# A turned up product in the last sparse layer, and expert answers gathered by choice instead of scattered

## The diff under test

In the second sparse part the weights become the stationary operand and the tokens the moving one, so the up product leaves units on the partitions: 48 products of 128 columns instead of 12 of 512. The units need no transpose; the bias becomes one column per unit block, broadcast over the slots, made once by eight small transposes, and its 39 broadcast loads go. In the first sparse part SyncE stores each answer tile in slot order (with the weight loads woven between), and GpSimd gathers the answers by choice with indirect DMAs, eight for the first lot and 24 adding ones for the others.

```diff
 # SyncE, first sparse part
-            for q in range(EARLY):
+            for q in range(STAGES):
                 early_load(q)
-            for b, landed in enumerate(scattered):
-                sp.wait_ge(landed, ...)
-            for half, landed in enumerate((y_in[0], y_second)):
-                for k in range(TOP1):
-                    lo = k * TOKENS + half * 2 * P
-                    sp.dma_start(y_stage[:, k, 2 * half:2 * half + 2], y_d[lo:lo + 2 * P]...).then_inc(landed, 16)
+            for t in range(SLOT_TILES):
+                sp.wait_ge(g_y, t + 1)
+                sp.dma_start(y_d[t * P:(t + 1) * P], glu_y[:, t % Y_RING]).then_inc(answers_stored[t % Y_RING], 16)
+                while early < EARLY and piece_tiles[...] <= t + 1:
+                    early_load(early)
+                    early += 1
 # GpSimd
-            for t in range(SLOT_TILES):
-                if t + 7 < SLOT_TILES:
-                    fetch(0, t + 7)
-                pool.wait_ge(g_y, t + 1)
-                pool.indirect_dma_start(out=y_d, out_offset=...dest[:, t:t + 1]..., in_=glu_y[:, t % Y_RING], ...)
-            for k in range(TOP1):
-                for g in range(1, LOTS):
-                    if k:
-                        pool.wait_ge(y_in[g], 16 * k)
-                    pool.dma_start(X[:, g * LOT:(g + 1) * LOT, :], y_d[...], accum_op=ALU.add).then_inc(y_in[g], 16)
+            for t in range(7, SLOT_TILES):
+                fetch(0, t)
+            for b, landed in enumerate(answers_stored):
+                pool.wait_ge(landed, ...)
+            for t in range(LOT):
+                for k in range(TOP1):
+                    pool.indirect_dma_start(out=y_stage[:, k, t], in_=y_d, in_offset=...slot[:, k, t:t + 1]...)
+            for g in range(1, LOTS):
+                for k in range(TOP1):
+                    if k:
+                        pool.wait_ge(y_in[g], 16 * LOT)
+                    for t in range(g * LOT, (g + 1) * LOT):
+                        pool.indirect_dma_start(out=X[:, t, :], in_=y_d, in_offset=...slot[:, k, t:t + 1]..., compute_op=ALU.add)
 # SyncE, second sparse part: bias_load (39 loads of 512 KB) gone; one load of b1 (8 x 1024)
 # ScalarE, VectorE: high and low parts read h instead of the transposed units
-                act.wait_ge(g_hT, SLOT_TILES + t + 1)
+                act.wait_ge(g_h, SLOT_TILES + t + 1)
 # VectorE
-                nc.vector.scalar_tensor_tensor(out=h[:, b, :], in0=ps[...], scalar=unscale[:, 0:1], in1=bias_rows[:, b], ...)
+                nc.vector.scalar_tensor_tensor(out=h[:, b, :]..., in0=ps[...], scalar=unscale[:, 0:1],
+                                               in1=at(bias_T, e).unsqueeze(2).broadcast_to((P, HCD, P)), ...)
 # TensorE
-                for half in range(2):
-                    cols = slice(512 * half, 512 * half + 512)
+                for j in range(HCD):
+                    out = ps[:, 2 * b + j // 4, j % 4 * P:(j % 4 + 1) * P]
+                    units = slice(j * P, (j + 1) * P)
                     for k in range(KC):
-                        ins = parts(ps[:, 2 * b + half, :], x16T[:, b, 0, k, :], x16T[:, b, 1, k, :], w[:, 0, k, cols], w[:, 1, k, cols], ...)
+                        ins = parts(out, w[:, 0, k, units], w[:, 1, k, units], x16T[:, b, 0, k, :], x16T[:, b, 1, k, :], ...)
-            def wide_units_T(t):
-                ...
-                transposed(5, h[:, t % 2], HCD).then_inc(g_hT, 1)
```

More of the change, by code:

```diff
@@ L110, in token_mixers @@
         comb_d = nc.dram_tensor("weights_by_expert", (E0, TOKENS), F32, kind="Internal").ap()
-        y_d = nc.dram_tensor("answers_by_choice", (TOP1 * TOKENS + SLOT_TILES * P, C), F32, kind="Internal").ap()
+        y_d = nc.dram_tensor("answers_by_choice", (SLOT_TILES * P, C), F32, kind="Internal").ap()
         X = sb("X", [P, TILES, C])
@@ L233, in token_mixers @@
         st = sb("st", [P, TILES, 6])
+        bias_T = st[:].rearrange("p t s -> p (t s)")[:, 0:E1 * HCD].rearrange("p (e j) -> p e j", e=E1)
         mean = sb("mean", [P, TILES])
@@ L250, in token_mixers @@
         ybuf = sb("ybuf", [P, 2, C])
-        bias_rows = X[:].rearrange("p t c -> p (t c)")[:, 0:2 * FD].rearrange("p (b n) -> p b n", b=2)
+        bias_rows = X[:].rearrange("p t c -> p (t c)")[0:E1, 0:FD]
         def row_buffers(words):
@@ L327, in token_mixers @@
         token = sb("token", [P, SLOT_TILES], I32)
-        dest = sb("dest", [P, SLOT_TILES], I32)
         slot_gate = sb("slot_gate", [P, SLOT_TILES])
@@ L394, in token_mixers @@
         tokens_ok = [sem(f"tokens_ok{i}") for i in range(2)]
-        dest_ok = sem("dest_ok")
         r_done = [sem(f"r_done{i}") for i in range(2)]
@@ L399, in token_mixers @@
         g_high = sem("g_high"); g_low = sem("g_low"); g_down = sem("g_down"); g_y = sem("g_y")
-        scattered = [sem(f"scattered{b}") for b in range(Y_RING)]
+        answers_stored = [sem(f"answers_stored{b}") for b in range(Y_RING)]
         added = sem("added")
@@ L405, in token_mixers @@
         out_stored = sem("out_stored")
-        bias_in = [sem(f"bias_in{b}") for b in range(2)]
+        bias_in = sem("bias_in")
+        bias_back = sem("bias_back")
         def row_tile(m):
@@ L542, in _ @@
             sp.wait_ge(raw_done, 2 * GLU_PIECES + LOOKS)
-            for q in range(EARLY):
+            for q in range(STAGES):
                 early_load(q)
-            for b, landed in enumerate(scattered):
-                sp.wait_ge(landed, 16 * ((SLOT_TILES - b + Y_RING - 1) // Y_RING))
-            for half, landed in enumerate((y_in[0], y_second)):
-                for k in range(TOP1):
-                    lo = k * TOKENS + half * 2 * P
-                    sp.dma_start(y_stage[:, k, 2 * half:2 * half + 2], y_d[lo:lo + 2 * P].rearrange("(t p) c -> p t c", p=P)).then_inc(landed, 16)
+            piece_tiles = [t for t in range(2, SLOT_TILES) if t % 3 != 2]
+            early = STAGES
+            for t in range(SLOT_TILES):
+                sp.wait_ge(g_y, t + 1)
+                sp.dma_start(y_d[t * P:(t + 1) * P], glu_y[:, t % Y_RING]).then_inc(answers_stored[t % Y_RING], 16)
+                while early < EARLY and piece_tiles[early - (STAGES if early < STAGED else 1)] <= t + 1:
+                    early_load(early)
+                    early += 1
+            while early < EARLY:
+                early_load(early)
+                early += 1
             def out_store(g):
@@ L567, in _ @@
                 if m % HCD == 3 and m > HCD:
-                    if m // HCD == LOTS - 1:
-                        sp.wait_ge(out_stored, 32)
+                    if m // HCD == 2:
+                        sp.wait_ge(out_stored, 16)
+                        sp.dma_start(bias_rows, b1_d[0:E1]).then_inc(bias_in, 16)
                     out_store(m // HCD - 1)
[L571 to L580, removed]
             out_store(LOTS - 1)
-            for t in range(2, SLOT_TILES):
-                bias_load(t)
             sp.wait_ge(added, 16 * SLOT_TILES)
@@ L683, in _ @@
                 fetch(0, t)
-            pool.wait_ge(dest_ok, 1)
-            for t in range(SLOT_TILES):
-                if t + 7 < SLOT_TILES:
-                    fetch(0, t + 7)
-                pool.wait_ge(g_y, t + 1)
-                pool.indirect_dma_start(out=y_d, out_offset=bass.IndirectOffsetOnAxis(ap=dest[:, t:t + 1], axis=0),
-                                        in_=glu_y[:, t % Y_RING], in_offset=None).then_inc(scattered[t % Y_RING], 16)
-            for b, landed in enumerate(scattered):
-                pool.wait_ge(landed, 16 * ((SLOT_TILES - b + Y_RING - 1) // Y_RING))
-            for k in range(TOP1):
-                for g in range(1, LOTS):
+            for t in range(7, SLOT_TILES):
+                fetch(0, t)
+            for b, landed in enumerate(answers_stored):
+                pool.wait_ge(landed, 16 * ((SLOT_TILES - b + Y_RING - 1) // Y_RING))
+            for t in range(LOT):
+                for k in range(TOP1):
+                    pool.indirect_dma_start(out=y_stage[:, k, t], out_offset=None, in_=y_d,
+                                            in_offset=bass.IndirectOffsetOnAxis(ap=slot[:, k, t:t + 1], axis=0)).then_inc(y_in[0] if t < LOT // 2 else y_second, 16)
+            for g in range(1, LOTS):
+                for k in range(TOP1):
                     if k:
-                        pool.wait_ge(y_in[g], 16 * k)
-                    pool.dma_start(X[:, g * LOT:(g + 1) * LOT, :], y_d[k * TOKENS + g * WIDE:k * TOKENS + (g + 1) * WIDE].rearrange("(t p) c -> p t c", p=P),
-                                   accum_op=ALU.add).then_inc(y_in[g], 16)
+                        pool.wait_ge(y_in[g], 16 * LOT)
+                    for t in range(g * LOT, (g + 1) * LOT):
+                        pool.indirect_dma_start(out=X[:, t, :], out_offset=None, in_=y_d,
```

(47 more changed lines are left out.)

## What the kernel has to compute

```python
def _L1_conv_ref(...):              # "first sparse part"
    ...
    rw, sel = jax.lax.top_k(probs, 2)
    ...
    for e in range(8):
        h = gelu(x @ w1[e].T, approximate=False) * (x @ w3[e].T)   # 256 units
        out = out + combine[:, e:e + 1] * (h @ w2[e].T)

def _L1_ffn_ref(...):               # shared expert, then "second sparse part"
    ...
    hs = gelu(x @ Ws1.T + bs1)      # 1024 units
    acc = hs @ Ws2.T + bs2
    h = gelu(einsum('btd,efd->btef', x, W1) + b1)     # 1024 units, two experts per token
    y = einsum('btef,edf->bted', h, W2) + b2
    acc = acc + einsum('bted,bte->btd', y, gates)
    return SCALE * acc
```

## Baseline

| what | before |
|---|---|
| median of 3 runs | 1094.7 us (1093.26 to 1097.23) |
| the profiled execution | 1093.14 us, span 1091.4 us |
| PE / DVE / ACT / POOL busy | 931.5 / 690.0 / 458.0 / 368.3 us |
| second sparse part, 827 to 1067 us | PE busy 238.62 of 240, DVE 121.37, ACT 76.23, POOL 88.66; clock 0.99 |
| between the parts, 678 to 703 us | PE busy 5.28 of 25, POOL 7.92; clock 0.50; DMA 223 GB/s |
| scatter of an answer tile in the first sparse part (L689) | 39 times, 0.99 us median on GpSimd |
| fetch of a tile's rows in the second sparse part (L675, at 952.80) | 0.99 us on GpSimd, after 0.30 us of issue |
| a weight load in the page's groups (L1713 PEld) | mean 100 ns |
| adding scatter in the second sparse part (L720) | 39 times, mean 1.585 us on GpSimd |

### One profiled run, no edit

The page is one execution under the profiler, slowest core; times in us unless marked ns, Lnnn a source line. Parts: engine busy times, 40 slices in busy tenths (PEclk is TensorE's granted clock), DMA queues, the critical chain, the costliest instruction groups (busy, mean ns, idle before and its releaser), DMA issues.

```text
span 1091.4 us, 19734 instructions
## 1 busy us (share of the span) xinstructions
PE 931.5 (85%) x6751; PEld 604.9 (55%) x6751; DVE 690.0 (63%) x1386; ACT 458.0 (42%) x685; POOL 368.3 (34%) x335
## 2 busy tenths in 40 slices
PE   3695799899999999999268885499787999999995
PEld 3452365565666566566245553267454777777773
DVE  6967466568568767965767765488774545454542
ACT  2323565533464333332247674377532333333331
POOL 5610122233333333332047775100031344334432
PEclk9765899999999999999779998599979999999998
DMA  7600311166366776661216754932133544454441
GB/s 251 201 1 1 75 58 54 61 185 203 112 187 195 203 198 211 190 181 43 97 59 207 222 185 122 221 86 90 58 97 98 132 120 119 123 135 120 118 115 20
DMA packets 71247, 140.56 MB, mean 129 GB/s; under 512 B 10819, under 2 KB 36600, under 8 KB 71155
## 3 DMA queue, kind: packets, MB, share of 16 engines
q1 hardware_dynamic: 56755, 115.70, 34.5%
q0 software_dynamic: 14400, 23.60, 10.4%
HBM read 122.36 MB, written 16.91 MB: 128 GB/s over the span
## 4 chain that ended last, share of the span: by engine, by line
PE 43%; issue 28%; POOL 12%; DVE 10%; DMA 4%; ACT 3%; POOLq 0%; SPq 0%; ACTq 0%; DVEq 0%
POOL h L668 12%; PE ps L1713 10%; PE ps L1714 10%; PE ps L1715 9%; PE ps L1708 4%; PE ps L1767 2%; PE ps L1970 2%; PE ps L1768 1%; DVE R L1479 1%; PE ps L2065 1%; PE ps L2063 1%; PE ps L2064 1%; DVE hT L1585 1%; DVE st L1041 1%; DMA R<-answers_by_choice 1%
## 5 line engine op out<-in xcount | busy, mean ns | idle before, releaser
L668 POOL TENSOR_TENSOR h<-h,R 128x512 f32<-128x512 f32 x96 | 127.5, 1328 | 334.5 <-ACT h L810 273.2
L1713 PE MATMUL ps<-R 128*128 128x512 f16 (+1 forms) x448 | 155.7, 360 | 23.7 <-DVE X L1100 9.4
L1714 PE MATMUL ps<-R 128*128 128x512 f16 (+1 forms) x448 | 155.6, 359 | 0.0
L1715 PE MATMUL ps<-R 128*128 128x512 f16 (+1 forms) x448 | 155.4, 359 | 0.0
L1246 DVE TENSOR_TENSOR h<-ps,h 128x512 f32<-128x512 f32 x96 | 66.2, 690 | 119.3 <-POOL h L668 119.0
L816 ACT ACTIVATE hT<-h 128x512 f16<-128x512 f32 x96 | 60.4, 630 | 177.4 <-DVE h L1246 171.5
L994 ACT ACTIVATE h<-h 128x1024 f32<-128x1024 f32 x39 | 41.2, 1057 | 175.1 <-DVE h L1686 175.1
L720 POOL DMA_INDIRECT out_tokens<-ybuf,token x39 | 61.8, 1585 | 153.6 <-DVE ybuf L1676 147.4
L1713 PE MATMUL ps<-R,hT 128*128 x390 | 106.4, 273 | 2.0 <-DVE h L1542 1.1
L1713 PE MATMUL ps<-R,xcur 128*128 x234 | 89.8, 384 | 21.0 <-issue 16.0
L1841 PE MATMUL ps<-R,hT 128*128 128x256 f16 x384 | 104.7, 273 | 2.5 <-DVE hT L1250 2.5
(11 more groups left out here) (327 smaller groups left out, 1988.8 us busy)
## 6 DMA issues: line engine op xcount, KB each, us to landing
R<-weights_by_expert SPq DMA_DIRECT2D x192, 128.0 KB, 3.6
R<-in_w SPq DMA_DIRECT2D x46, 512.0 KB, 3.9
spare<-in_w SPq DMA_DIRECT2D x42, 512.0 KB, 4.2
X<-in_b SPq DMA_DIRECT2D x39, 512.0 KB, 3.9
R<-in_wgu SPq DMA_DIRECT2D x32, 192.0 KB, 5.5
R<-in_wd SPq DMA_DIRECT2D x8, 384.0 KB, 5.4
X<-answers_by_choice POOLq DMA_DIRECT2D x6, 512.0 KB, 10.7
X<-in_x SPq DMA_DIRECT2D x4, 512.0 KB, 6.1
```

The lines of the kernel that those rows point to most:

```text
L668: pool.tensor_tensor(s_gate[:, b], s_gate[:, b], combs[:, n % RING], ALU.mult).then_inc(m_comb, 1)
L1713: nc.tensor.matmul(out, a_hi, w_hi, start=start, stop=False)
L1714: nc.tensor.matmul(out, a_hi, w_lo, start=False, stop=False)
L1715: return nc.tensor.matmul(out, a_lo, w_hi, start=False, stop=stop)
```

## Measured

Slower: a run takes 8.0% more time than it did.

The changed kernel takes 1182.37 us (median of 4 runs, 1180.69 to 1184.44); the kernel before, in runs beside it, 1094.57 us. The ratio is 1.080, 95% interval 1.077 to 1.083: the kernel became 8% slower, where 2.3% faster was forecast.

The account below looks back on a forecast made before the run. The prediction took TensorE to bound the second sparse part. From 1094.7 us it took 32 for shorter tiles and 1 for the tail, then added 4 for gathers and 3 for VectorE waits: about 1069 us, range 1060 to 1081.

Parts of the forecast that it names:

- TensorE is the bound in the second sparse part, 6.42 us a tile.: Second sparse part, kernel before: an unbroken string of matmuls on TensorE, one slot tile following the other after 6.42 us.
- A weight load hides behind 128 columns, 48 products take 2.64 us, a tile 5.6 us.: Up product, second sparse part: 36 more loads cost nothing, 48 products take 2.64 us, a tile 5.6 us, 0.83 less.
- the term 48 x 0.055 = 2.64 us: Turned up product: 48 products of 128 columns at 0.055 us each, the pace of the f16 transposes.
- the forecast's 32 us over 39 tiles: Second sparse part: each tile 0.83 us shorter, a saving of 32 us over 39 tiles.
- The strongest way to the other side is that short products with register-addressed weights take 0.10 us each through loading, 1153 us.: Rival, second sparse part: loading holds the products; 48 take 4.8 us, a tile 7.75, the kernel 1153; slower had chance 0.05.
- The chance of 0.05: Whole kernel: the chance given to it becoming slower; faster had 0.93, within 0.3% 0.02.
- Scatters leaving GpSimd in the first sparse part gain nothing.: First sparse part: taking the scatters off GpSimd saves no time, as TensorE sets the pace there.
- Some 4 us more before the first lot, 3 us for the third lot's additions.: Before the shared steps: eight gathers add about 4 us to the chain; VectorE may wait 3 us for the third lot.
- The sum of 7 us: Between the first layer's sparse part and the shared steps: the two added costs, 4 us and 3 us, together.

## Review

### Why the prediction was wrong

The main cause: the turned up product puts 32 register sums per tile into TensorE's instruction stream, and the stream, not the array, then sets the pace of the short products. With the weights at a fixed address, all 48 products and 48 weight loads kept, the kernel took 1090.97 us instead of 1182.37; with the turned part put alone into the kernel before it took 1157.95 us instead of 1091.31 in runs beside it, so 66.6 of the 88 us come from it. (The sums cost 91 us; the turned product, with fewer transposes, gave some 27 back.) The rest comes from the first sparse part: some 17 us from weight pieces issued late, some 10 us from the gathers.

- "TensorE is the bound in the second sparse part, 6.42 us a tile." Right for the kernel before, though 6.42 is one tile and the mean was 6.32. In the changed kernel TensorE is still the bound, but in another sense: the array waits for its own stream.
- "A weight load hides behind 128 columns, 48 products take 2.64 us, a tile 5.6 us." As to the loads this was right to 0.04 us: with fixed addresses the up product took 2.68 us, and the mean distance of the answers was 5.64 us, 0.68 less than before, or 27 of the forecast's 32 us over 39 tiles. The step that failed is the inference from loads to the product as a whole, the term 48 x 0.055 = 2.64 us. The products taken as a measure (the Gram products at 0.029 us, the transposes at 0.055) read fixed addresses. The weights of the turned product are chosen by a register, each slice needs a sum ahead of its load, and nothing in the forecast had a price for it. Measured: 4.26 us for the up product, of which 32 sums at 0.124 us account for 3.97, and a mean of 7.97 us a tile instead of 5.6.
- The size of that price stands in the trace: the register sums start 0.124 us apart, with one, two or three pairs of load and product between them. The array needs 0.17 us for three products of 128 columns. With two sums, 0.248 us, they take 0.25. With the low parts of the weights at a fixed address, which leaves one sum, they take 0.17, and the kernel took 1104.86 us (one run). The old up product had two sums to three products of 512 columns, 0.65 us of array time, and hid them; the down product has two to three products of 256 columns, 0.33 us, and hides them still.
- The read of the expert number was not in the sum of the forecast either. It sits ahead of every up and every down product, and cost nothing before, when 12 transposes (1.1 us) lay ahead of the second one. Its records take 0.64 us of the stream. With a late stream it shows: 0.70 us ahead of the down product. Read once instead of twice the kernel took 1159.23 us, 23 us less. With fixed addresses and both reads the gap ahead of the down product was gone: a stream that is ahead of the array hides a read, one that is behind does not.
- "The strongest way to the other side is that short products with register-addressed weights take 0.10 us each through loading, 1153 us." The place and the size were near (0.089 us each measured, 1158 us with the turned part alone), the mechanism was not, so the nearness is luck: the 0.10 us that the page of the profile has for a load is a span that overlaps, and with fixed addresses the same 48 loads left the products 0.056 us apart. The chance of 0.05 was too small.
- "Scatters leaving GpSimd in the first sparse part gain nothing." Right for GpSimd, but the same edit moved the weight loads, and the forecast didn't look at them. SyncE issues the last four pieces only when the piece before each is used up, ScalarE waits 21.6 us for them, and the last answer leaves 17 us later (692.1 against 675.0). With the pieces issued as their buffers allow the kernel took 1165.54 us, 17 us less. This is the second missed step.
- "Some 4 us more before the first lot, 3 us for the third lot's additions." The sum of 7 us was near, its split was not: from the last store (or scatter) the second half of the first lot's additions begins after 14.3 us (692.1 to 706.4) instead of 12.0 (675.0 to 687.0), 2 us more; the additions of the second and third lot wait 6.7 us. With the gathers alone and the pieces in time the kernel is 10.2 us slower than before (ratio 1.010).

In the Trainium skill, "TensorE: Matmul & The Clock Gate", section "Wait — 56ns, not 53.3ns?", warm matmuls of 128 columns start 55.6 ns apart; the run with fixed addresses shows 0.056 us with a weight load ahead of each. The same page's section "Back-to-back issue gap" gives about 81 ns for a stream of such pairs, an estimate of 3.9 us for 48; the same run measured 2.68, and the measurement decides. The Trainium skill's "Advanced Engine Details and Errata", section "Sequencer Loop", says that the sequencer pushes engine instructions into a queue and starts executing control instructions in its microcode; the trace agrees in so far as the sums keep their 0.124 us whether one, two or three pairs of load and product lie between them.

What stays open: what fills the 0.124 us, as the record of a sum is only 0.046 us long, and the rest of the 4.26 us (0.29). The number of sums was varied, their kind was not.

### What to carry to other kernels

Before products are cut shorter, count what else stands in TensorE's stream per product: register sums for slices chosen at run time and reads of the register itself hide only behind enough columns, here one sum behind 384 columns and not two. Measure a pace on products of the same kind of address, since fixed and register-chosen ones differ by 1.6 us for 48 products. And when a transfer moves to a queue that also issues weight loads, compare the issue time of each load with the old ones: four late pieces cost 17 us here.

### What the runs showed of the hardware that was not expected

- Register sums in TensorE's stream start 0.124 us apart, whatever number of pairs of weight load and product lies between them (one to three); pairs alone have been seen 0.029 us apart. In the up product the cost shows only where the sums take longer than the array: 16 sums a tile cost nothing there and 0.35 us in the gaps around the down product, 32 cost 2.33 in all (mean tile distances 5.64, 5.99 and 7.97 us).
- 48 products of 128 columns with a weight load each ran 0.056 us apart without a break; the spans of 0.10 us that the profile shows for the loads say nothing about pace.
- A read of a register from SBUF in TensorE's stream takes 0.64 us of the stream, and cost 0.0 or 0.70 us of time with the same instructions ahead of it except the sums: what counts is how far the stream is ahead of the array.
